# A graph-transformer layer: edges sorted by source as two halves, the second one beside the stream of the first

## The diff under test

The edges are split into two halves by edge number. Each half is sorted by source on its own (128 x 1024 keys, 10 levels in the row where there were 11). Only the first half's sort stays ahead of the stream; the second half's is the first piece of the shadow, and GpSimd waits for its places ahead of block 98 of 196. Each half has its own running sum, so each node has two last places, two gathered rows and two masks, which are added in the node stage. The shadow's budget per block goes from 7.1 to 8.6. In the attention the update of the running state of block b-1 moves behind the product of the values of block b, and the queries of block b+1 take its place; TensorE then waits for each row of the state by itself.

```diff
+LH = L1 // 2
+KH = KC // 2
...
-    def __init__(self, bufs):
-        self.bufs = bufs
-        self.final = 1 + FREE_STEPS + sum(13 + j for j in range(7))
+    def __init__(self, bufs, bits, before=None):
+        self.bits, self.width = bits, 1 << bits
...
+        self.in_rows = bits * (bits + 1) // 2
+        self.final = 1 + self.in_rows + sum(2 + bits + j for j in range(7))
...
-    for k in range(1, 12):
+    for k in range(1, plan.bits + 1):
...
+def make_keys(v, st, z, h, part):
+
+    xi, yi = z.x[:, 0:KH].bitcast(I32), z.y[:, 0:KH].bitcast(I32)
+    n = part.stop - part.start
+    st.then(v.tensor_scalar(yi[0:LP, 0:n], z.src[0:LP, part], NODE0, None, ALU.add))
+    st.then(v.tensor_scalar(yi[0:LP, 0:n], yi[0:LP, 0:n], 18, None, ALU.logical_shift_left))
+    st.then(v.tensor_tensor(xi[0:LP, 0:n], yi[0:LP, 0:n], z.eid[0:LP, part], ALU.bitwise_or))
...
+def load_places(q, t, z, h, s_loaded):
+
+    at = h * P * KH
+    q.dma_start(z.t1, bass.AP(tensor=t["keys1"].tensor, offset=at, ap=[[LH, P], [1, LH + 1]])).then_inc(s_loaded, 16)
...
+def sort_plans(z):
+
+    early = SortPlan((z.x, z.y), 10)
+    late = SortPlan((z.x, z.y), 10, early)
+    return early, late, SortPlan((z.x, z.y), 11, late)
...
+                if b == B1 // 2:
+                    pool.wait_ge(s_late, 1)
...
         def shadow(dve, v, st):
 
+            st.then(v.memset(z.x[:, 0:KH].bitcast(I32), DUMMY))
+            make_keys(v, st, z, 1, slice(EC // 2, EC))
+            yield 4.0
+            for cost in sort_vector(dve, v, m, late, z.half, s_step, s_half):
+                yield cost
+            dve.wait_ge(s_step, late.done)
+            v.memset(z.prev1, 0).then_inc(s_lkey, 1)
+            yield 0.2
+            dve.wait_ge(s_lt1, 32)
+            read_places(v, st, z, 1)
+            v.memset(z.goes1[:, LH:LH + 1], 0.0).then_inc(s_late, 1)
+            yield 4.0
...
+                    if c == LH:
+                        scan.then(v.tensor_copy(z.saved, z.rows[:, (r - 1) % RING1, GB - 1, :]))
+                        continue
...
-                spent = spend(8.0 + 7.1 * (b + 1), spent)
+                spent = spend(8.0 + 8.6 * (b + 1), spent)
...
-                for b in range(CB):
-                    col = slice(c * CB + b, c * CB + b + 1)
-                    pool.indirect_dma_start(out=sg[:, b, :], out_offset=None, in_=t["sums"][:, :],
-                                            in_offset=bass.IndirectOffsetOnAxis(ap=m.lastpos[:, col], axis=0)
-                                            ).then_inc(s["node_rows_gathered"], 16)
+                for h in range(2):
+                    for b in range(CB):
+                        col = slice(c * CB + b, c * CB + b + 1)
+                        pool.indirect_dma_start(out=sg[:, h, b, :], out_offset=None, in_=t["sums"][:, :],
+                                                in_offset=bass.IndirectOffsetOnAxis(ap=m.lastpos[:, h, col], axis=0)
+                                                ).then_inc(s["node_rows_gathered"], 16)
...
+                for h in range(2):
+                    st.add(v.tensor_tensor(sg[:, h], sg[:, h], m.hashalf[:, h, c * CB:(c + 1) * CB].unsqueeze(2).to_broadcast([P, CB, FE]),
+                                           ALU.mult))
+                st.wait()
+                v.tensor_tensor(sg[:, 0], sg[:, 0], sg[:, 1], ALU.add).then_inc(s["sums_masked"], 1)
...
-                if b:
-                    update(b - 1)
+                if b + 1 < B2:
+                    queries(b + 1)
                 dve.wait_ge(s_prob, b + 1)
                 for i in range(RB):
                     values = kv[:, g, i * S:(i + 1) * S, D:KW].rearrange("p c (h w) -> p c h w", w=HW)
                     v.tensor_tensor(values, values, prob[:, i * S:(i + 1) * S].unsqueeze(3).to_broadcast([P, S, HEADS, HW]),
                                     ALU.mult).then_inc(s_val, 1)
+                if b:
+                    update(b - 1)
...
-                if b:
-                    pe.wait_ge(s_upd, b)
                 for i in range(RB):
+                    if b and i < RB - 1:
+                        pe.wait_ge(s_tmp, (RB - 1) * (b - 1) + i + 1)
+                    elif b:
+                        pe.wait_ge(s_upd, b)
```

More of the change, by code:

```diff
@@ L102, in allocate @@
     m.sem = lambda name: ctx.enter_context(nc.semaphore(name))
+    m.sort_sems = [m.sem(name) for name in ("sort_steps", "sort_turned", "sort_halves")]
     m.bank = [ctx.enter_context(nc.psum_tensor(f"bank{k}", [P, 512], F32)) for k in range(8)]
@@ L140, in cut @@
     return v, at + words
-FREE_STEPS = 66
 class SortPlan:
-    def __init__(self, bufs):
-        self.bufs = bufs
-        self.final = 1 + FREE_STEPS + sum(13 + j for j in range(7))
+    def __init__(self, bufs, bits, before=None):
+        self.bits, self.width = bits, 1 << bits
+        self.base, self.turn0, self.half0 = (before.done, before.turn_done, before.half_done) if before else (0, 0, 0)
+        self.bufs = [x[:, 0:self.width] for x in bufs]
+        self.banks = self.width // 512
+        self.in_rows = bits * (bits + 1) // 2
+        self.final = 1 + self.in_rows + sum(2 + bits + j for j in range(7))
+        self.done = self.base + self.final
+        self.turn_done = self.turn0 + 7 * 2 * self.banks
+        self.half_done = self.half0 + 7 * (self.banks + self.banks // 2)
     def flipped(self, j):
-        return 1 + FREE_STEPS + sum(13 + i for i in range(j)) + 1
+        return 1 + self.in_rows + sum(2 + self.bits + i for i in range(j)) + 1
     def turned(self, j):
@@ L162, in buf, with order @@
         return self.bufs[n % 2]
+    def order(self):
+        return [b + h for b in range(self.banks // 2) for h in (0, self.banks // 2)]
 def sort_vector(dve, v, m, plan, half, s_step, s_half):
@@ L168, in sort_vector @@
     n = 0
+    pairs, nb = plan.width // 2, plan.banks
+    halves_per_level = nb + nb // 2
+    each = 2.5 * plan.width / KC
     def halves(x, d):
@@ L184, in sort_vector @@
     n = 1
-    yield 1.2
-    for k in range(1, 12):
+    yield each / 2
+    for k in range(1, plan.bits + 1):
         d = 1 << (k - 1)
@@ L189, in sort_vector @@
         n += 1
-        yield 2.5
+        yield each
         while d > 1:
@@ L194, in sort_vector @@
             n += 1
-            yield 2.5
+            yield each
     for j in range(7):
-        dve.wait_ge(s_step, n)
+        dve.wait_ge(s_step, plan.base + n)
         v.tensor_scalar(plan.buf(n + 1), plan.buf(n), m.flip[:, j:j + 1], None, ALU.mult).then_inc(s_step, 1)
@@ L200, in sort_vector @@
         assert n == plan.flipped(j)
-        yield 1.2
+        yield each / 2
         d = 1 << j
         to = plan.buf(n + 1)
-        for b in range(4):
+        for b in range(nb):
             here = halves(bank[b][:, :], d)
@@ L212, in sort_vector @@
         n += 1
-        yield 5.0
+        yield 2 * each
         while d > 1:
@@ L217, in sort_vector @@
             n += 1
-            yield 2.5
+            yield each
         assert n == plan.turned(j)
         to = plan.buf(n + 1)
-        for b in range(2):
+        for b in range(nb // 2):
             other = half[:, b * 512:(b + 1) * 512]
-            dve.wait_ge(s_half, 6 * j + 5 + b)
+            dve.wait_ge(s_half, plan.half0 + halves_per_level * j + nb + b + 1)
             v.tensor_tensor(to[:, b * 512:(b + 1) * 512], bank[b][:, :], other, ALU.min)
-            ins = v.tensor_tensor(to[:, 1024 + b * 512:1024 + (b + 1) * 512], bank[b][:, :], other, ALU.max)
+            ins = v.tensor_tensor(to[:, pairs + b * 512:pairs + (b + 1) * 512], bank[b][:, :], other, ALU.max)
         ins.then_inc(s_step, 1)
         n += 1
-        yield 5.0
-        d = 512
+        yield 2 * each
+        d = pairs // 2
         while d >= 1:
@@ L241, in sort_tensor @@
         x = plan.buf(plan.flipped(j))
-        pe.wait_ge(s_step, plan.flipped(j))
-        for b in range(4):
+        pe.wait_ge(s_step, plan.base + plan.flipped(j))
+        for b in range(plan.banks):
             for q in range(4 * b, 4 * b + 4):
@@ L247, in sort_tensor @@
         x = plan.buf(plan.turned(j))
-        pe.wait_ge(s_step, plan.turned(j))
-        for b in (0, 2, 1, 3):
+        pe.wait_ge(s_step, plan.base + plan.turned(j))
+        for b in plan.order():
             for q in range(4 * b, 4 * b + 4):
@@ L252, in sort_tensor, with sort_scalar @@
             tr.then_inc(s_turn, 1)
-def sort_scalar(act, nc, m, half, s_turn, s_half):
-    bank = m.bank
+def sort_scalar(act, nc, m, plan, half, s_turn, s_half):
+    bank, nb = m.bank, plan.banks
     for j in range(7):
         d = 1 << j
-        for b in range(4):
-            act.wait_ge(s_turn, 8 * j + b + 1)
+        for b in range(nb):
+            act.wait_ge(s_turn, plan.turn0 + 2 * nb * j + b + 1)
             upper = bank[b][:, :].rearrange("p (g two d) -> p g two d", two=2, d=d)[:, :, 1, :]
@@ L263, in sort_scalar @@
                                  ACT.Copy).then_inc(s_half, 1)
```

(120 more changed lines are left out.)

91 lines of the change are left out of this document (52 added, 39 removed).

## What the kernel has to compute

```python
out_deg = minimum(segment_sum(ones, src), 511); in_deg = minimum(segment_sum(ones, dst), 511)
sum3d = segment_sum(edge_attr @ W_sum + b_sum, src)            # sums over the edges of a source node
x = x + (h + z_in[in_deg] + z_out[out_deg] + cent + vor + sum3d)   # h = layernorm(x)
x = x + moe_ffn(layernorm(x))
s = einsum("ehd,ehd->eh", q[src], k[dst])                      # 200,000 edges, 8 heads
p = exp(s - segment_max(s, src)[src])
att = segment_sum((p / segment_sum(p, src)[src])[:, :, None] * v[dst], src)
x = x + att @ Wo + bo
x = x + moe_ffn_2(layernorm(x))
```

## Baseline

| what | value |
|---|---|
| time, median of 3 runs | 6483.4 us (6482.53 to 6489.51) |
| profiled execution, its own time | 6490.45 us |
| span of its profile | 6488.7 us |
| VectorE busy | 4693.7 us (72%) |
| GpSimd busy | 3531.9 us (54%) |
| TensorE busy | 2958.5 us (46%) |
| ScalarE busy | 717.6 us (11%) |
| mean granted TensorE clock | 0.696 |

### One profiled run, no edit

How to read it: one execution, slowest core, us unless ns; L and a number is a source line. 1 busy time by engine, 2 the same in 40 slices (tenths; PEclk the granted TensorE clock), 3 DMA queues, 4 the chain that set the end, 5 groups by cost and what they waited for, 6 DMA issues and landing times. The chain is left out here.

```text
span 6488.7 us, 41273 instructions
## 1 busy us (share of the span) xinstructions
PE 2958.5 (46%) x12477; PEld 2280.3 (35%) x12477; DVE 4693.7 (72%) x7975; ACT 717.6 (11%) x1992; POOL 3531.9 (54%) x3562
## 2 busy tenths in 40 slices
PE   0113333333000100599999444444444444444698
PEld 0113333333000000376766333333333333334565
DVE  9886666666888772555663699999999999984333
ACT  0000000000000000232332011111111111111221
POOL 0007777777777777322110577777777777753000
PEclk9655555555555555699999677777777777776799
DMA  0006444444232233112110688888888888862000
GB/s 10 0 11 185 152 150 150 152 151 151 92 94 92 92 104 107 47 39 77 54 43 29 196 267 267 267 266 266 268 268 268 267 267 267 266 191 66 26 23 17
DMA packets 339334, 925.62 MB, mean 143 GB/s; under 512 B 84356, under 2 KB 123505, under 8 KB 338854
## 3 DMA queue, kind: packets, MB, share of 16 engines
q0 software_dynamic: 198384, 588.63, 30.9%
q1 hardware_dynamic: 116202, 325.22, 13.3%
q10 hardware_dynamic: 24524, 9.13, 0.6%
HBM read 662.99 MB, written 259.74 MB: 142 GB/s over the span
## 5 line engine op out<-in xcount | busy, mean ns | idle before, releaser
L481 POOL DMA_INDIRECT big<-in_edge_attr,big x1568 | 1628.7, 1039 | 957.1 <-POOLq L322 479.6
L1467 POOL DMA_INDIRECT big<-keys_values,idx x1712 | 1622.7, 948 | 521.5 <-issue 512.7
L1616 PE MATMUL bank<-big,ident 128*128 128x264 f32 x3424 | 1023.7, 470 | 1137.9 <-DVE big L1578 1137.9
L1616 PEld LDWEIGHTS bank<-big,ident 128*128 128x128 f32 x3424 | 806.9, 239 | 1354.5 <-issue 1156.9
L646 DVE SCALAR_TENSOR_TENSOR big<-big 128x128 f32<-128x128 f32 x1567 | 556.5, 355 | 672.1 <-DMA big<-in_edge_attr,big 623.3
L664 PE MATMUL bank<-big 128*128 128x64 bf16 x3200 | 408.5, 302 | 731.4 <-DVE big L531 731.4
L664 PEld LDWEIGHTS bank<-big 128*128 128x128 bf16 x3200 | 374.9, 146 | 764.8 <-DVE big L531 759.8
L1554 DVE TENSOR_TENSOR big<-big,bank 128x1024 f32<-128x1024 f32 x428 | 493.8, 1216 | 57.6 <-DMA big<-keys_values,idx 55.9
L1578 DVE TENSOR_TENSOR big<-big,bank 128x1056 f32<-128x1056 f32 x428 | 508.0, 1248 | 3.9 <-ACT bank L1635 0.3
L1558 DVE TENSOR_REDUCE big<-big 128x128 f32<-128x4096 f32 x107 | 472.9, 4420 | 3.7
L245 PE MATMUL bank<-ident,big 128*128 128x128 f32 x224 | 51.1, 423 | 919.1 <-DVE big L198 919.1
(11 more groups left out here) (340 smaller groups left out, 4125.9 us busy)
## 6 DMA issues: line engine op xcount, KB each, us to landing
running_sums<-big SPq DMA_DIRECT2D x196, 512.0 KB
running_attention<-big SPq DMA_DIRECT2D x107, 544.0 KB, 4.5
queries_by_row<-big SPq DMA_DIRECT2D x107, 512.0 KB, 4.0
big<-queries_by_row SPq DMA_DIRECT2D x107, 512.0 KB, 6.2
big<-keys_values,idx POOLq DMA_INDIRECT x1712, 3.9
big<-in_edge_attr,big POOLq DMA_INDIRECT x1568
keys_values<-big SPq DMA_DIRECT2D x7, 1820.0 KB, 6.9
x_after_layer<-big SPq DMA_DIRECT2D x7, 896.0 KB, 5.6
```

The source lines that it names most:

```text
L481: pool.indirect_dma_start(out=z.rows[:, r, k, :], out_offset=None, in_=w["edge_attr_128"][:, :], in_offset=bass.IndirectOffsetOnAxis(ap=z. ...
L1467: pool.indirect_dma_start(out=kv[:, r, k, :], out_offset=None, in_=t["kv"][:, :], in_offset=bass.IndirectOffsetOnAxis(ap=m.idx2[:, c:c + 1 ...
L1616: mm = pe.matmul(weighted(i), lhsT=m.ident[:, :], rhs=kv[:, b % RINGK, i * S + j, D:KW], start=(j == 0), stop=(j == S - 1), skip_group_che ...
```

## Expected

VectorE alone was taken to bound the time ahead of the stream, GpSimd's issuing the stream. The terms -215 + 26 + 30 + 8 + 12 = -139 us gave 6345 us, range 6285 to 6405.

## Measured

Run time went down by 2.4%.

The changed kernel takes 6325.98 us (median of 8 runs, 6321.48 to 6328.71); the kernel before, run beside it, 6482.3 us. The ratio is 0.9759, 95% interval 0.9748 to 0.9769: 156 us faster. The profiled execution has a span of 6327.8 us where it was 6488.7 us, 160.9 us less.

What follows compares the result with a forecast made beforehand.

Steps and rivals of the forecast that it cites:

- The first sort: Ahead of the stream: sorting half as many keys leaves about 215 of some 430 us, so the stream starts about 215 us earlier.
- The stream's give-back: In the stream of gathers: 26 us for slower issue and some 30 us for VectorE binding in both sorts.
- slower issue beside the late sort: In the stream: 232 gathers beside the second half's sort at 0.11 us more each, 26 us.
- VectorE binding slightly in both sorts: In the stream: a sorting block takes VectorE 11.5 us against 11.3 us of issue, some 30 us more.
- The second step: In the stream's sorting blocks: VectorE binds slightly, 11.5 us against 11.3 us of issue, some 30 us more.
- The way to the other side: Over the whole stream: added VectorE work slows 1568 gathers to 1.50 us from 1.36, 220 us back, about 6510 us; slower: 0.05.
- Tails and masks: Two tails add about 8 us; 49 more gathers and the masks in the node stage about 12 us.
- The attention's order: In the attention: reordering VectorE's work shortens no GpSimd issue, so nothing is expected, within 20 us.

## Review

### Why the prediction was right in its sum and wrong in how the stream gives back

The forecast was 6345 us, 6285 to 6405, 139 us less than before; the kernel took 6325.98 us, 156 us less.

**The main cause of the outcome: the stream of gathers starts 224.3 us earlier, because only half the keys are sorted ahead of it, and the other half's sort beside the stream costs it only 59.5 us.** The first gather moved from 489.8 to 265.5 us. With the change's other two parts alone (the budget and the attention's order) the kernel took 6485.72 us beside 6489.89 us, ratio 0.9985 to 1.0005: they are worth nothing measurable. With the second half's sort moved ahead of the stream too, the first gather came 253.1 us later, the gathers took 62.4 us less, and the kernel took 6518.84 us beside 6489.89 us, more than before the change. So the gain is the hiding, not a smaller sort.

**The first sort, forecast 215 us shorter: 224.3 us.** The step was right. A step over half the width takes 1.33 us, where two operations of 1.2 us took 2.40 us, and there are fewer steps: from the first step to the last the sort takes 240.8 us (14.5 to 255.2), where it took 459.4 us (16.4 to 475.8) and not the 430 us of the forecast. The other 5.6 us lie ahead of the sort and behind it.

**The stream's give-back, forecast 26 + 30 = 56 us: 59.5 us, but of other parts.** Two things were forecast: slower issue beside the late sort (26 us), and VectorE binding slightly in both sorts (30 us), at 11.5 us a block where the gathers need 11.3 us. The gathers' own time grew by 18.0 us and the idle time between them by 41.5 us; that the two errors nearly cancel is luck. The second step failed in its place and its size. VectorE bound in the late sort alone, at 12.0 us a block of eight gathers: GpSimd waited there 38.9 us for the running sums in a stretch of 280 us, and in the second sort no wait was over 0.3 us. Nor did the 30 us follow from the forecast's own figures: 0.2 us a block, over the 29 blocks it gave the late sort and the 55 that the second sort took (437 gathers, 1553 to 2198 us), are 17 us. The prediction took the budget at its word: 8.6 counted as about 8.5 us of sort. But for half the width the budget counts half of everything, 1.25 us a step and 3.1 us for a flip and a merge, and these take 1.33 us and 4.02 us, of which 1.63 us is one wait for transposed values; what each instruction and each wait costs does not halve with the width. With the late sort's steps counted 1.34 times as dear, and nothing else changed, the waits went and the kernel took 6290.39 us, 35.6 us less than the change itself.

**Slower issue beside the late sort, forecast at 26 us: 18.0 us, and of another form.** The forecast carried a rate over: 1.41 us a gather beside the full-width sort against 1.30 us beside the counting, for 232 gathers. That rate did not come. A gather beside the late sort takes 1.005 us by itself (187.95 us for 187), no more than beside the counting (230.52 us for 229), where one beside the second sort of the kernel before took 1.105 us (235.39 us for 213). The 18.0 us are spread over the stream: against 0.944 us each, the mean of the 291 gathers that meet no VectorE operation, the gathers beside the late sort (217, from 269 to 590 us) are some 15 us longer in all, those beside the second sort 7 us longer than before the change, and the others 4 us shorter. With the late sort's steps counted as dearer the gathers' own time was 23.9 us more than before the change, and nothing else was left of the give-back.

**What delays a gather was not in the prediction.** Gathers that begin while VectorE runs a sorting operation with two inputs in SBUF take longer by about what is left of it (1.98 us for one that began 0.06 us behind the start of a 1.22 us operation), and four idle operations a block of that kind, in 80 blocks, cost 26.9 us (6352.65 against 6325.8 us with the second input in PSUM, at the same VectorE time). The Trainium skill, page SBUF — State Buffer, section Who interferes with whom, states the general rule: "A DVE instruction with two SBUF inputs contends with a GpSimd instruction that reads SBUF". By that rule the attention, whose products take one input from PSUM, would leave the gathers alone, and the trace agrees: 946 ns a gather there beside a VectorE that is busy for 958 of 1000 us, and 1153 ns beside the second sort, where VectorE is busy for 262 of 300 us (237.52 us for 206 gathers). That a gather is delayed as such an instruction is what the two kernels with the idle operations show.

**The way to the other side, 1.50 us a gather over the whole stream.** That rate was met, 280 us for 187 gathers, but only while the late sort ran; the mean over the stream is 1.38 us (2165.8 / 1568). It had been 1.34 us (2106.3 / 1568) and not 1.36, so this way would have cost 246 us and not 220.

**Tails and masks, forecast 8 + 12 = 20 us: 5.1 + 4.2 = 9.3 us.** No row stood behind either term. TensorE binds most of the node stage (busy for 299.62 us of 300 in its middle), which leaves room for the second row gathered for each node. The 4.2 us lie within what the stage varies by: with the change's other two parts alone, and the same node stage as before, it took 1016.8 us where it took 1025.8.

**The attention's order, forecast at nothing: -3.8 us in the profile, and nothing measurable when tried without the split.** Both engines stood at 20.0 us a block, and GpSimd's issue did not change: 801 gathers in 1000 us, 799 before. With the dearer late sort, and the same new order, the attention took 2143.9 us, as before the change.

### What to carry to other kernels

Where one engine prepares data for a long stream, prepare only the first part ahead of it and the rest beside it: here 253 us of sorting cost 62 us beside a stream that GpSimd's issue bounds. Work that is paced by a budget must be priced by what it takes in the trace, waits included, and again when its width changes: the wrong price cost 35.6 us, beside a gain of 156 us. When a queue of GpSimd's gathers binds, look at where VectorE's inputs lie, and not only at how busy it is.

### What the runs showed of the hardware

A VectorE operation delays a gather by where its inputs lie: 1.047 us a gather beside operations with both inputs in SBUF, 1.003 us beside the same with one in PSUM, and 1.98 us for a single gather that began 0.06 us behind the start of a 1.2 us operation. Two input tensors are not the only case: of the five gathers that begin beside the late sort's flips, which read one tensor and a factor for each partition, both from SBUF, four take 1.08 us and one 0.95 us. What decides for such operations was not tried.

TensorE's granted clock in the counting stretch was 0.50 before (its 1.2 GHz level) and 1.00 after (2.4 GHz), with the same instructions; the first sort of the kernel before had already run at 0.75 in the mean, that of the changed kernel at 1.00. The counting's matmuls took 302 ns in the mean before and 301 ns after, and all 3200 of them kept TensorE busy for 408.5 and 405.5 us, so the level was worth nothing here. It goes with the split: between 600 and 1200 us it was 0.50 in the kernel with the other two parts alone, and 1.00 in the one with both half sorts ahead of the stream, which was no faster than the kernel before. Why the clock kept its level in one kernel and not in the other stays open.
